# Bias and ones columns of two projections: from bias matmuls on TensorE and copies on ScalarE to VectorE adds at the emptying of the banks

**Profiler page.** The page is one execution under the profiler, slowest core; times in us unless marked ns, Lnnn a source line. Parts: engine busy times, 40 slices in busy tenths (PEclk is TensorE's granted clock), DMA queues, the critical chain, the costliest instruction groups (busy, mean ns, idle before and its releaser), DMA issues.

```text
span 1022.1 us, 17098 instructions
## 1 busy us (share of the span) xinstructions
PE 949.8 (93%) x6016; PEld 807.7 (79%) x6016; DVE 747.7 (73%) x2016; ACT 790.8 (77%) x1633; POOL 436.3 (43%) x318
## 2 busy tenths in 40 slices
PE   1568989999999999999999999999999999999984
PEld 1345978889788888978798887978888897989873
DVE  4648676777869687786968778696877778495843
ACT  0358797879789787978978797896979789687862
POOL 1015263361807346280725527171543718172801
PEclk9779999999999999999999999999999999999997
DMA  6011010102010020201002020100202000000001
GB/s 216 0 63 63 8 55 1 63 1 84 1 63 21 1 83 2 83 1 63 21 1 84 1 83 1 69 16 7 78 1 83 2 21 1 2 21 21 2 21 41
DMA packets 28036, 37.01 MB, mean 36 GB/s; under 512 B 937, under 2 KB 19376, under 8 KB 27952
## 3 DMA queue, kind: packets, MB, share of 16 engines
q1 hardware_dynamic: 27952, 35.93, 10.4%
HBM read 27.53 MB, written 8.39 MB: 35 GB/s over the span
## 4 chain that ended last, share of the span: by engine, by line
PE 68%; ACT 16%; DVE 7%; issue 5%; POOL 3%; SPq 1%; DMA 1%; POOLq 0%; ACTq 0%; DVEq 0%
PE bank L325 13%; PE bank L349 11%; PE bank L360 10%; PE bank L288 8%; PE bank L245 7%; PE bank L208 7%; ACT logit L667 6%; PE bank L259 5%; ACT logit L687 4%; POOL logit L518 3%; PE bank L337 3%; ACT logit L684 1%; PE bank L270 1%; DVE mask L816 1%; DVE logit L916 1%
## 5 line engine op out<-in xcount | busy, mean ns | idle before, releaser
L518 POOL TENSOR_TENSOR logit<-logit,mask 128x1024 f32<-128x1024 f32 x160 | 340.4, 2142 | 86.9 <-ACT logit L667 86.9
L325 PEld LDWEIGHTS bank<-xl,logit 128*128 128x128 f32 x2048 | 245.5, 192 | 7.0 <-ACT logit L687 1.3
L325 PE MATMUL bank<-xl,logit 128*128 128x129 f32 x2048 | 249.1, 275 | 1.1 <-ACT logit L687 1.1
L904 DVE CUSTOM_DVE_ANT_0 junk<-bank,mask_T 128x512 bf16<-128x512 f32 x320 | 201.2, 684 | 37.2 <-PE bank L208 36.7
L667 ACT ACTIVATE logit<-bank,xl 128x512 f32<-128x512 f32 x320 | 201.2, 697 | 11.4 <-PE bank L208 11.4
L916 DVE TENSOR_TENSOR logit<-logit,bank 128x1024 f32<-128x1024 f32 x160 | 192.2, 1211 | 19.0 <-PE bank L208 19.0
L532 POOL TENSOR_TENSOR rstd<-var_eps,minus_half 128x4 f32<-128x4 f32 x16 | 16.3, 1017 | 353.9 <-DVE var_eps L877 353.9
L245 PE MATMUL bank<-attn,xs 128*128 128x512 f32 x256 | 121.9, 622 | 23.8 <-ACT xs L623 23.8
L288 PE MATMUL bank<-w_t,x1T 128*128 128x258 f32 (+1 forms) x512 | 133.9, 384 | 0.0
L696 ACT ACTIVATE hid<-bank,rden 128x128 f32<-128x128 f32 x256 | 75.2, 382 | 67.6 <-DVE rden L924 67.6
L360 PE MATMUL bank<-xl,logit 128*128 128x257 f32 x512 | 123.6, 386 | 4.1 <-ACT logit L687 4.1
(11 more groups left out here) (91 smaller groups left out, 1337.2 us busy)
## 6 DMA issues: line engine op xcount, KB each, us to landing
adj_t<-in_adj_dram SPq DMA_DIRECT2D x16, 1024.0 KB, 6.4
x_t<-in_x_dram SPq DMA_DIRECT2D x16, 512.0 KB, 3.9
out_dram<-out_t SPq DMA_DIRECT2D x16, 512.0 KB, 2.9
w_t<-in_L_gnn_W_dram SPq DMA_DIRECT2D x3, 256.0 KB, 7.0
w_t<-in_L_gnn_W_dram SPq DMA_DIRECT2D x1, 512.0 KB, 6.2
hid_T<-in_L_gnn_a_dram SPq DMA_DIRECT2D x1, 256.0 KB, 7.0
hid_T<-in_L_gnn_att_src_dram SPq DMA_DIRECT2D x1, 256.0 KB, 7.5
hid_T<-in_L_gnn_att_dst_dram SPq DMA_DIRECT2D x1, 256.0 KB, 6.8
```

Of the source, the lines that this page charges most:

```text
L325: last = nc.tensor.matmul(u.bank[:, j * D1:(j + 1) * D1], logit[n][:, k, q * P:(q + 1) * P], xl1[g % 2][:, k, n * D1:(n + 1) * D1], start= ...
L518: nc.gpsimd.tensor_tensor(logit[n][:, b, :], logit[n][:, b, :], mask[g % 4][:, b, :], ALU.add).then_inc(masked_ready[layer], 1)
L904: last = nc.vector.tensor_tensor_reduce(junk[:, b, :], u.bank[:], mask_T[g % 4][:, b, :], 1.0, LOWEST, ALU.add, ALU.max, top[:, n, b:b + 1])
```

**Starting point.**

| | before |
|---|---|
| median of 3 runs | 1022.47 us |
| profiled execution: own time / span in the trace | 1023.87 us / 1022.1 us |
| TensorE matmul busy (PE) | 949.8 us (93%) |
| TensorE weight load busy (PEld, overlaps PE) | 807.7 us (79%) |
| VectorE busy (DVE) | 747.7 us (73%) |
| ScalarE busy (ACT) | 790.8 us (77%) |
| GpSimd busy (POOL) | 436.3 us (43%) |
| chain that ended last, by engine | PE 68%, ACT 16%, DVE 7%, issue 5%, POOL 3% |
| mean granted TensorE clock | 0.978 of full speed |

**Computes.**

```python
# x: (16, 512, 256) f32, adj: (16, 512, 512) int32
x = layernorm(x + L0(x, W, a, adj))             # attention, softmax over axis 1, leaky_relu
mask = (adj > 0) | eye(512)
def gat_layer(x, mask, W, a_src, a_dst, bias, concat):
    xl = (x @ W).reshape(B, N, H, F)
    e = leaky_relu(asrc[:, :, None, :] + adst[:, None, :, :], 0.2)   # asrc, adst = xl . a_src, xl . a_dst
    attn = softmax(where(mask[..., None], e, -1e9), axis=1)
    out = einsum('bsdh,bshf->bdhf', attn, xl)
    return (concat heads or mean over heads)(out) + bias
h = elu(gat_layer(x, mask, W1, ..., b1, concat=True))     # W1: 256 x 512, 4 heads of 128
x = layernorm(x + gat_layer(h, mask, W2, ..., b2, concat=False))     # W2: 512 x 256
```

**Modification.** The twelve bias matmuls of each graph go, with `ones_b`, `bias3` and the preparation of its three rows. The bias, the ones and the zeros now stand in an f32 tile `bias_t`, filled on all 128 partitions by two broadcast DMAs and three GpSimd memsets. VectorE empties the `xl1` and `xl2` banks with an add of `bias_t`, where ScalarE copied them. The orders of all four engines' steps are other ones: among the rest, the last three halves of `xl1` and all `hid_rows` now stand at the head of the next step's list. The diff is cut: ScalarE's and GpSimd's orders are left out, and so are the removed names of small buffers and semaphores.

```diff
-        ones_b = sb("ones_b", [P, P], BF16)
-        bias3 = sb("bias3", [P, W1 + W2], BF16)
+        bias_t = sb("bias_t", [P, W1 + W2])
...
                 if g == 0 and q == 0 and h == 0:
-                    pe.wait_ge(bias3_in, 32)
                     pe.wait_ge(through_ready, THROUGH)
...
-                nc.tensor.matmul(u.bank[:, 0:n], ones_b[:], bias3[:, cols], start=True, stop=False)
                 for k in range(KF):
                     last = nc.tensor.matmul(u.bank[:, 0:n], x1T[:, k, q * P:(q + 1) * P], w1_t[:, k, cols],
-                                            start=False, stop=(k == KF - 1))
+                                            start=(k == 0), stop=(k == KF - 1))
                 last.then_inc(u.full, 1)
...
-                nc.tensor.matmul(u.bank[:, 0:W2], ones_b[:], bias3[:, W1:], start=True, stop=False)
                 for k in range(KH):
                     last = nc.tensor.matmul(u.bank[:, 0:W2], hid_T[:, k, q * P:(q + 1) * P], w2_t[:, k, :],
-                                            start=False, stop=(k == KH - 1))
+                                            start=(k == 0), stop=(k == KH - 1))
                 last.then_inc(u.full, 1)
...
             def step(t):
+                product2(t - 5, 1)
+                xl1_half(t - 3, 2, 1)
+                hid_rows(t - 4, 0)
+                xl1_half(t - 3, 3, 0)
+                hid_rows(t - 4, 1)
+                xl1_half(t - 3, 3, 1)
+                product2(t - 5, 2)
+                a_row(t - 3, 0)
+                hid_rows(t - 4, 2)
+                b_row(t - 3, 0)
+                hid_rows(t - 4, 3)
+                a_row(t - 3, 1)
+                b_row(t - 3, 1)
+                product2(t - 5, 3)
+                a_row(t - 3, 2)
                 wa0_rows(t)
-                product2(t - 5, 3)
-                b_row(t - 3, 1)
                 xl2_block(t - 4, 0)
+                b_row(t - 3, 2)
+                xl2_block(t - 4, 1)
                 gather0(t - 1, 0)
                 c_row(t - 3, 0)
-                xl2_block(t - 4, 1)
-                b_row(t - 3, 2)
+                xl2_block(t - 4, 2)
                 x1_rows(t - 2, 0)
-                xl2_block(t - 4, 2)
+                a_row(t - 3, 3)
+                xl2_block(t - 4, 3)
+                b_row(t - 3, 3)
                 x1_rows(t - 2, 1)
+                b_row(t - 4, LAST)
                 c_row(t - 3, 1)
-                xl2_block(t - 4, 3)
-                a_row(t - 3, 3)
-                b_row(t - 3, 3)
-                b_row(t - 4, LAST)
                 a_row(t - 4, LAST)
                 gather0(t - 1, 1)
+                head(t - 3, 0, 0)
+                c_row(t - 3, 2)
+                head(t - 3, 0, 1)
+                c_row(t - 3, 3)
+                head(t - 3, 1, 0)
                 xl1_half(t - 2, 0, 0)
-                c_row(t - 3, 2)
-                head(t - 3, 0, 0)
+                head(t - 3, 1, 1)
+                mask_rows(t, 0)
                 xl1_half(t - 2, 0, 1)
-                head(t - 3, 0, 1)
+                mask_rows(t, 1)
+                s_row(t)
+                c_row(t - 4, LAST)
                 xl1_half(t - 2, 1, 0)
-                head(t - 3, 1, 0)
-                mask_rows(t, 0)
-                c_row(t - 3, 3)
-                s_row(t)
-                head(t - 3, 1, 1)
-                mask_rows(t, 1)
+                head(t - 3, 2, 0)
+                hidden0(t - 1, 0)
                 xl1_half(t - 2, 1, 1)
-                hidden0(t - 1, 0)
-                head(t - 3, 2, 0)
+                hidden0(t - 1, 1)
+                head(t - 3, 2, 1)
                 xl1_half(t - 2, 2, 0)
-                c_row(t - 4, LAST)
-                hidden0(t - 1, 1)
-                xl1_half(t - 2, 2, 1)
-                head(t - 3, 2, 1)
-                xl1_half(t - 2, 3, 0)
                 head(t - 3, 3, 0)
-                xl1_half(t - 2, 3, 1)
+                product2(t - 4, 0)
                 head(t - 3, 3, 1)
-                product2(t - 4, 0)
-                a_row(t - 2, 0)
-                hid_rows(t - 3, 0)
-                product2(t - 4, 1)
-                hid_rows(t - 3, 1)
-                product2(t - 4, 2)
-                hid_rows(t - 3, 2)
-                a_row(t - 2, 1)
-                b_row(t - 2, 0)
-                hid_rows(t - 3, 3)
-                a_row(t - 2, 2)
 
...
-                sp.dma_start(bias_row[:, 0:AB].rearrange("p (h f) -> p h f", h=H)[:, :, 0:D],
-                             b1.rearrange("(a h f) -> a h f", a=1, h=H)).then_inc(bias_in, 16)
-                sp.dma_start(bias_row[:, W1 + 2:W1 + 2 + F], b2.rearrange("(a f) -> a f", a=1)).then_inc(bias_in, 16)
+                sp.dma_start(bias_t[:, 0:AB].rearrange("p (h f) -> p h f", h=H)[:, :, 0:D],
+                             b1.rearrange("(a h f) -> a h f", a=1, h=H).broadcast_to([P, H, D])).then_inc(bias_in, 16)
+                sp.dma_start(bias_t[:, W1 + 2:W1 + 2 + F],
+                             b2.rearrange("(a f) -> a f", a=1).broadcast_to([P, F])).then_inc(bias_in, 16)
...
-            nc.gpsimd.memset(bias3[:], 0.0).then_inc(bias_clear, 1)
+            const(nc.gpsimd.memset(bias_t[:, 0:AB].rearrange("p (h f) -> p h f", h=H)[:, :, D:], 1.0))
+            const(nc.gpsimd.memset(bias_t[:, AB:W1 + 2], 0.0))
+            const(nc.gpsimd.memset(bias_t[:, W1 + W2 - 1:], 1.0))
...
-            def xl1_out(g, q, h):
-                if not live(g):
-                    return
-                u = ring.full_for(act, "xl1", g, q, h)
-                cols = slice(0, HALF) if h == 0 else slice(HALF, W1)
-                nc.scalar.copy(xl1[g % 2][:, q, cols], u.bank[:, 0:cols.stop - cols.start]).then_inc(u.free, 1)
...
-            def xl2_out(g, q):
-                if not live(g):
-                    return
-                u = ring.full_for(act, "xl2", g, q)
-                nc.scalar.copy(xl2[:, q, :], u.bank[:, 0:W2]).then_inc(u.free, 1)
...
+            def xl1_out(g, q, h):
+                if not live(g):
+                    return
+                if g == 0 and q == 0 and h == 0:
+                    dve.wait_ge(pool_consts, POOL_CONSTS)
+                    dve.wait_ge(bias_in, 32)
+                u = ring.full_for(dve, "xl1", g, q, h)
+                cols = slice(0, HALF) if h == 0 else slice(HALF, W1)
+                nc.vector.tensor_tensor(xl1[g % 2][:, q, cols], u.bank[:, 0:cols.stop - cols.start], bias_t[:, cols],
+                                        ALU.add).then_inc(u.free, 1)
+
+            def xl2_out(g, q):
+                if not live(g):
+                    return
+                u = ring.full_for(dve, "xl2", g, q)
+                nc.vector.tensor_tensor(xl2[:, q, :], u.bank[:, 0:W2], bias_t[:, W1:], ALU.add).then_inc(u.free, 1)
...
-            def split_bias():
-                dve.wait_ge(bias_in, 32)
-                nc.vector.memset(bias_row[:, D:AB:D1], 1.0).then_inc(bias_steps, 1)
...
             def step(t):
-                spreads(t - 2)
+                denominators2(t - 5, 0)
                 denominators(t - 4, 3, 1)
+                summed2(t - 5, 0)
+                xl1_out(t - 3, 2, 1)
+                denominators2(t - 5, 1)
+                xl1_out(t - 3, 3, 0)
+                summed2(t - 5, 1)
+                hid_cols(t - 4, 1)
+                xl1_out(t - 3, 3, 1)
+                elu(t - 4, 1)
+                denominators2(t - 5, 2)
+                summed2(t - 5, 2)
                 maxima(t - 3, 0)
-                elu(t - 4, 1)
-                denominators2(t - 5, 0)
-                denominators2(t - 5, 1)
-                summed2(t - 5, 0)
-                summed2(t - 5, 1)
-                denominators2(t - 5, 2)
-                hid_cols(t - 4, 1)
                 hid_cols(t - 4, 3)
-                summed2(t - 5, 2)
                 rden_0(t - 1)
                 maxima(t - 3, 1)
                 denominators2(t - 5, 3)
@@ -1034,41 +992,50 @@
                 summed2(t - 5, 3)
                 maxima(t - 3, 2)
                 dot_x(t)
+                xl2_out(t - 4, 0)
                 shifted(t - 3, 0, 0)
-                spreads2(t - 5)
+                xl2_out(t - 4, 1)
                 shifted(t - 3, 0, 1)
-                x1_cols(t - 2)
+                xl2_out(t - 4, 2)
+                xl2_out(t - 4, 3)
+                maxima(t - 3, 3)
                 shifted(t - 3, 1, 0)
                 shifted(t - 3, 1, 1)
-                maxima(t - 3, 3)
+                x1_cols(t - 2)
                 maxima(t - 4, LAST)
+                denominators(t - 3, 0, 0)
                 shifted(t - 3, 2, 0)
-                make_mask(t)
-                denominators(t - 3, 0, 0)
-                gathered0(t - 1)
                 denominators(t - 3, 0, 1)
                 shifted(t - 3, 2, 1)
+                make_mask(t)
+                gathered0(t - 1)
                 denominators(t - 3, 1, 0)
+                shifted(t - 3, 3, 0)
```

(117 more changed lines are left out.)

**Estimate beforehand.** TensorE was taken to bound the kernel: 1022.5 - 21 (matmuls) - 3 (start) + 3 (waits), about 1001 us, with a little for a less lucky order in fill and drain 1003 us; between 993 and 1017 in 8 cases of 10.

**After the run.** Run time went down by 3.9%.

The changed kernel takes 983.65 us (median of 4 runs, 983.0 to 984.29), the kernel before 1023.22 us beside it (4 runs). The ratio is 0.9607, with a 95% interval of 0.9594 to 0.962: 39.6 us less, about twice what was forecast.

A forecast was written before the change was run, and what follows sets the result against it.

The forecast's parts named there:

- The matmuls: On TensorE's queue, 192 removed bias matmuls at a pitch of 0.11 us each take 21 us off.
- The waits: In the packed stretch, an add behind a long VectorE operation keeps its bank and holds up TensorE; 3 us charged.
- what ScalarE loses: ScalarE loses about as much work as VectorE gains and isn't the limit; no gain was counted for it.
- VectorE at 88 to 89%: VectorE's load with the adds: 49 to 50 us of work in a step of 55.7 us.
- an add: On VectorE, one add from PSUM of about 260 columns takes 0.41 to 0.48 us, 5 to 6 us per graph.
- window of 57 us for a step: The step length before the change, holding 44 us of VectorE work, from which VectorE's new load was figured.
- The start: At the start, removing the 5.23 us bias DMA and VectorE's splitting may give some 3 us, unless weight DMAs bind.
- The way to a slower kernel: Each of twelve adds per graph makes TensorE wait 0.2 us: 38 us of waits, about 1036 us; slower given 0.10.

**Why the prediction was right in direction and wrong in size.**

**The main cause.** The gain of 39.6 us needs both halves of the change: the work taken off TensorE and ScalarE, and lists in which VectorE's adds come in time. The new lists alone gave nothing (1022.97 us, ratio 0.9987). The adds on VectorE in the old lists made the kernel slower (1043.91 us, ratio 1.019), although they take the same 21 us off TensorE. Together they took 983.65 us. Counted along one path of kernels, the new lists alone gave 1 us, the emptying by VectorE's adds on top of them 17 us, the removed splitting 4.5 us and the removed matmuls 17 us; another order of the steps would share it out otherwise. In TensorE's own account of the profiled runs (the distance from each matmul's start to the next one's, with all beyond its median put down as waiting), its work fell by 20.9 us, its waits in the middle by 9.5 us and its waits in the fill, until all graphs' pieces run side by side, by 11.0 us.

**The matmuls: right.** The forecast put a bias matmul at its distance to the next one, 0.11 us, and not at its record of 0.27 us: 21 us. The queue's work fell by 20.9 us. Put back alone into the changed kernel, the matmuls cost 17.4 us, because the slower TensorE then met fewer late banks: its waits in the middle fell from 3.2 to 0.7 us.

**The waits: the step that failed, with the wrong sign.** The forecast took TensorE for packed, put what ScalarE loses at nothing ("isn't the limit"), read "VectorE at 88 to 89%" as a source of new waits and charged 3 us. VectorE came to 88% (402.53 of 455.60 us) and an add to 0.42 us, as estimated, yet the waits in the middle fell from 12.7 to 3.2 us. Two things were missed. The kernel before had three waits of TensorE for a bank in each graph, 0.97 us together, that its busy share of 99% hid, since matmul records overlap. Two of the three banks were emptied by VectorE behind its mask operation and one by ScalarE, and the new lists alone removed all three. And the lighter ScalarE counts: with the new lists and the copies left on ScalarE, TensorE waited 0.89 us per graph for the last copy of the first projection, which stood behind four exponentials, and nothing was gained. The 19 us between the forecast of 1003 us and the result are, in the account, some 12.5 us here and 8 us at the start, less 1 us in the drain and some small terms.

The forecast also took its window of 57 us for a step; a graph took 58.95 us. With the true step its sum for VectorE gives 88 to 90%, so nothing hung on this.

**The start: mis-sized.** The forecast gave 3 us for the removed splitting of the bias rows. Put back alone it cost 4.5 us; the first mask transposes started at 16.10 us without it and at 20.22 us with it. The fill's waits fell by 11.0 us in all. The other 6 us appeared only in kernels that had both the adds and the new lists, and in the old lists even the early start gave nothing (47.3 us of waits against 47.8); which piece gives them was not isolated. The granted clock is a rival: it was 0.89 on average over the first 140 us before and 0.93 after, and by an estimate from the distances the matmuls at half the clock cost 8.1 us of TensorE there before and 3.9 after. The runs speak against it: of 13 further runs of the kernel before, those with a mean clock of 0.985 took 1024.46 us in the median and those with 0.978 took 1023.57 us.

**The way to a slower kernel: real, and avoided by the order.** The forecast's case for about 1036 us was that each add makes TensorE wait 0.2 us. In the old lists the adds did come late: 4.05 us per graph lay beyond the queue's work, 0.84 us of them matmuls at half the clock, and the time was 1043.91 us. It isn't spread over the twelve adds: 2.13 us hung on one, the last add of the second projection, 0.42 us long, which stood behind 2.34 us of subtractions. The place of one piece of VectorE's list shows how much this is worth. Put back ahead of the last adds, the statistics of the output rows cost the changed kernel 27 us (1010.62 us). Moved behind the first layer's maxima in the old lists, they gave 19.5 us (1024.36 us). That kernel is still 40 us above the changed one, at the same load per engine. Of its 2.66 us of waits per graph 0.81 us still hang on that add and 1.79 us on two banks that VectorE empties behind its mask operation; which of the other moves of the lists removes them was not taken apart.

**What to carry to other kernels.**

Where one engine is packed, look for its waits in the distances between its instructions, not in its busy share, and ask of each bank who empties it and what stands ahead of that in the emptier's list. Work moved to an engine with room is worth what its place in that engine's order makes it: here the same move made the kernel 20 us slower in the old lists and, with new ones, 40 us faster. A short operation that the bottleneck needs at once should not stand behind a long one that nobody waits for.

**What the runs showed of the hardware that was not expected.**

A VectorE operation on 4 elements per partition, the addition of epsilon to the variances, took 0.17 us in the changed kernel. When its place fell under a GpSimd tensor operation on 1024 elements, it took 1.27 to 1.95 us (median 1.53) in 14 of 16 records, and in each of these it ended 0.02 to 0.03 us after GpSimd's operation, for example at 490.52 against 490.50 us; in the two others GpSimd was idle, and it took 0.17 us. The four statistics just ahead of it ran under the same GpSimd operation and took 1.40 us, as they do in the changed kernel without it. The mask's operation took 1.22 us at the start, where GpSimd was idle, and a median of 2.87 us later: in one graph of the changed kernel 2.52 us from 490.84 us, of which 1.43 us lay under a GpSimd operation that ended at 492.27 us. The Trainium skill states, in "SBUF — State Buffer", section "SBUF: two separate sides", that VectorE and GpSimd share a pair of SBUF ports as an exclusive lock, taken for a whole instruction by a GpSimd operation or by a VectorE operation in a 2-port mode (or with two SBUF inputs, against a GpSimd operation that reads SBUF), and that the other fully blocks; the rows of the small operation agree with that. They do not show in which mode VectorE's operations ran.
